# A recommendation tower on one core: layers one group closer to their features, 1 KB scratch rows, table splits that read PSUM, and loads in parts

**Profiler page.** How to read it: one execution, slowest core, us unless ns; L and a number is a source line. 1 busy time by engine, 2 the same in 40 slices (tenths; PEclk the granted TensorE clock), 3 DMA queues, 4 the chain that set the end, 5 groups by cost and what they waited for, 6 DMA issues and landing times.

```text
span 382.2 us, 13200 instructions
## 1 busy us (share of the span) xinstructions
PE 335.4 (88%) x6088; PEld 301.5 (79%) x6088; DVE 184.2 (48%) x90; ACT 124.8 (33%) x215; POOL 259.7 (68%) x275
## 2 busy tenths in 40 slices
PE   0788867686799899999799999999999999999995
PEld 0778757676788789889788898889888898888774
DVE  3899990337442297227532497227824396200000
ACT  2343441242223341334233341324222343324211
POOL 4877877777777777777777777777777777760200
PEclk9999995799899999999899999999999999999999
DMA  7766536944422445126421445125432533250400
GB/s 203 174 166 175 147 80 163 283 153 121 117 73 57 156 114 138 51 58 203 132 73 50 157 122 130 57 57 196 109 101 56 190 82 82 92 175 22 161 17 0
DMA packets 31460, 44.86 MB, mean 117 GB/s; under 512 B 17843, under 2 KB 23219, under 8 KB 31406
## 3 DMA queue, kind: packets, MB, share of 16 engines
q1 hardware_dynamic: 22038, 26.32, 22.9%
q0 software_dynamic: 8576, 17.44, 17.2%
q10 hardware_dynamic: 792, 0.26, 0.4%
HBM read 33.50 MB, written 10.49 MB: 115 GB/s over the span
## 4 chain that ended last, share of the span: by engine, by line
PE 56%; POOL 28%; issue 10%; DMA 3%; DVE 2%; ACT 1%; ACTq 0%; DVEq 0%
POOL rows L324 27%; PE look_ps L354 20%; PE mid_ps L392 10%; PE layer_ps L410 10%; PE layer_ps L419 7%; PE mid_ps L366 5%; PE layer_ps L407 3%; DVE match L523 2%; POOL extra L335 2%; DMA rows<-in_table,index 1%; DMA index<-in_index 1%; PE layer_ps L427 1%; ACT hidden L602 0%; ACT hidden L596 0%; ACTq L216 0%
## 5 line engine op out<-in xcount | busy, mean ns | idle before, releaser
L324 POOL DMA_INDIRECT rows<-in_table,index x256 | 248.2, 970 | 81.8 <-issue 75.0
L523 DVE TENSOR_TENSOR match<-look_ids,row_number_ps 125x2048 fp32r<-125x2048 int16 x76 | 172.6, 2286 | 141.5 <-PE look_ps L354 135.4
L354 PE MATMUL look_ps<-match,table_high 125*128 125x256 f32 x608 | 159.9, 299 | 19.3 <-DVE table_low L531 17.5
L354 PE MATMUL look_ps<-match,table_low 125*128 125x256 f32 x608 | 153.7, 289 | 0.0
L354 PEld LDWEIGHTS look_ps<-match,table_high 125*128 125x128 f32 x608 | 120.7, 198 | 24.0 <-issue 14.3
L354 PEld LDWEIGHTS look_ps<-match,table_low 125*128 125x128 f32 x608 | 120.8, 199 | 0.2 <-issue 0.2
L392 PEld LDWEIGHTS mid_ps<-turned 128*32 128x32 f32 x4096 | 46.3, 111 | 18.1 <-issue 14.5
L392 PE MATMUL mid_ps<-turned 128*32 128x27 f32 x4096 | 55.5, 197 | 4.9 <-ACT turned L580 1.5
L366 PE MATMUL mid_ps<-identity,rows 128*128 128x128 f32 x256 | 42.1, 289 | 16.6 <-DMA rows<-in_table,index 14.0
L565 ACT COPY turned<-look_ps 128x512 f32<-128x512 f32 (+1 forms) x40 | 31.8, 795 | 71.7 <-PE look_ps L354 71.7
L576 ACT COPY turned<-mid_ps 128x512 f32<-128x512 f32 x64 | 42.7, 673 | 26.2 <-PE mid_ps L366 25.8
(11 more groups left out here) (25 smaller groups left out, 52.1 us busy)
## 6 DMA issues: line engine op xcount, KB each, us to landing
scratch<-grams SPq DMA_DIRECT2D x8, 864.0 KB, 3.8
look_ids<-in_look_rows SPq DMA_DIRECT2D x40, 128.0 KB
rows<-in_table,index POOLq DMA_INDIRECT x256
scratch<-grams SPq DMA_DIRECT2D x8, 416.0 KB, 5.1
pairs<-scratch SPq DMA_DIRECT2D x88, 29.2 KB
grams<-in_table SPq DMA_DIRECT2D x4, 448.0 KB
pairs<-in_table SPq DMA_DIRECT2D x3, 448.0 KB
hidden<-in_table SPq DMA_DIRECT2D x3, 448.0 KB
```

Of the source, the lines that this page charges most:

```text
L324: pool.indirect_dma_start(out=rows[j % 2][:, at, :], out_offset=None, in_=tables[GATHERED[at]], in_offset=bass.IndirectOffsetOnAxis(ap=ind ...
L354: last = nc.tensor.matmul(look_ps[pair % 2][:, r % 2, :], part[0:table_rows, r, c, :], match[number % 2][0:table_rows, c, :], start=(c == ...
L523: nc.vector.tensor_tensor(match[number % 2][0:table_rows], look_ids[b][0:table_rows, r % 2].unsqueeze(1).broadcast_to(shape), row_number_p ...
```

**Starting point.**

| what | value |
|---|---|
| median of 3 runs | 383.88 us (383.86 to 384.89) |
| the profiled execution: time, span | 384.17 us, 382.2 us |
| granted TensorE clock, mean | 0.973 |
| TensorE matmuls busy | 335.4 us (88%) |
| GpSimd busy | 259.7 us (68%) |
| VectorE busy | 184.2 us (48%) |
| ScalarE busy | 124.8 us (33%) |
| chain that ended last | PE 56%, POOL 28%, issue 10% |
| scratch stores, issue to landing | 864 KB in 3.8 us, 416 KB in 5.1 us (medians) |

**Reference program.**

```python
e = jnp.stack([tbl_k[ids[:, k]] for k in range(26)], axis=1)         # 2048 x 26 x 128
combined = jnp.concatenate([dense[:, None, :], e], axis=1)           # 2048 x 27 x 128
z = jnp.einsum('bnd,bmd->bnm', combined, combined)[:, triu_i, triu_j]  # 351 pairs of each sample
h = jnp.concatenate([dense, z, dense], axis=1)
h = jnp.maximum(h @ W_top1 + b_top1, 0.0)                            # 607 -> 512
h = jnp.maximum(h @ W_top2 + b_top2, 0.0)                            # 512 -> 256
y = h @ W_top3                                                       # 256 -> 1
```

**Modification.**

- The layers of a group run in the step of the next group, not of the one after it. In the last group, group 6's layers stand between and behind the last gram steps. In the steps a `look` now stands ahead of each of the first transposes.
- The scratch has all four quarters of the samples side by side, 256 bytes each, 1 KB together. A repack stores one quarter in each of four DMAs, in pieces of 256 bytes, and reads each chunk with one DMA of 1 KB rows instead of four of 256 bytes. The repeated columns are written by a second ScalarE copy in each gram step, into a wider `grams`.
- ScalarE copies each raw table into PSUM, in the space of the layers. VectorE's subtraction for the low part reads it from there. The raw buffer is free once it is copied.
- The weights and the dense features come in parts, behind gram steps 1, 2 and 3 and the first repack.

Cut to its core (the renaming of the layers' PSUM tile, `mid_order`, the stores of y and ScalarE's order of evictions in the steps, which follows TensorE's, are left out):

```diff
-        grams = sbuf("grams", [P, FEATURES, IN_QUAD])
+        grams = sbuf("grams", [P, WIDTH, IN_QUAD])
...
-        scratch = nc.dram_tensor("scratch", (QUADS, ROW, WIDTH, IN_QUAD), fp32).ap()
+        scratch = nc.dram_tensor("scratch", (ROW, WIDTH, QUADS, IN_QUAD), fp32).ap()
...
-        layer_ps = [psum(f"layer_ps{b}", [P, 2, N]) for b in range(2)]
+        layer_ps = psum("layer_ps", [P, 2, 2, N])
         row_number_ps = psum("row_number_ps", [P, PARTS])
+        raw_ps = layer_ps[0:table_rows].rearrange("p h o n -> p (h o n)")
...
-        SCRATCH_DMAS = 2 * 16
-        PAIRS_DMAS = CHUNKS * QUADS * 16
+        SCRATCH_DMAS = QUADS * 16
+        PAIRS_DMAS = CHUNKS * 16
...
         def load_pairs(eng, g, c, signal):
-            for s in range(QUADS):
-                first = s * ROW * WIDTH + c * CHUNK_I * (WIDTH + 1) + 1
-                skewed = bass.AP(scratch.tensor, first * IN_QUAD,
-                                 [[(WIDTH + 1) * IN_QUAD, CHUNK_I], [IN_QUAD, SHIFTS], [1, IN_QUAD]])
-                eng.dma_start(pairs[0:CHUNK_ROWS, g % 2, c, s * IN_QUAD:(s + 1) * IN_QUAD], skewed).then_inc(signal, 16)
+            first = c * CHUNK_I * (WIDTH + 1) + 1
+            skewed = bass.AP(scratch.tensor, first * N, [[(WIDTH + 1) * N, CHUNK_I], [N, SHIFTS], [1, N]])
+            eng.dma_start(pairs[0:CHUNK_ROWS, g % 2, c, :], skewed).then_inc(signal, 16)
...
-                after(sp, tables_split, r - RAWS + 1)
+                after(sp, raw_copied, r - RAWS + 1)
...
                 after(sp, pairs_in, PAIRS_DMAS * g)
-                flat = scratch.rearrange("s i j x -> (s i) j x")
-                sp.dma_start(flat[:, 0:FEATURES], grams[:]).then_inc(scratch_in, 16)
-                sp.dma_start(flat[:, FEATURES:WIDTH], grams[:, 0:SHIFTS]).then_inc(scratch_in, 16)
+                for s in range(QUADS):
+                    sp.dma_start(scratch[:, :, s], grams[s * ROW:(s + 1) * ROW]).then_inc(scratch_in, 16)
...
             sp.wait_ge(gram_done, 1)
             load_look_ids(2, 0)
-            sp.dma_start(dense[:, N:], dense_t[:, N:]).then_inc(dense_rest_in, 16)
             load_look_ids(2, 1)
             sp.dma_start(w1_dense_sum[:], w1_dense[:, 0, :]).then_inc(w1_dense_in, 16)
             sp.dma_start(w1_dense_second, w1_dense[:, 1, :]).then_inc(w1_dense_in, 16)
+            sp.wait_ge(gram_done, 2)
             load_look_ids(2, 2)
+            sp.dma_start(dense[:, N:2 * N], dense_t[:, N:2 * N]).then_inc(dense_second_in, 16)
             sp.dma_start(w1_pairs_sb[0:CHUNK_ROWS], w1_pairs).then_inc(weights_in, 16)
             sp.dma_start(b1_sb[:], b1).then_inc(weights_in, 16)
+            sp.wait_ge(gram_done, 3)
             sp.dma_start(w2_sb[:], w2).then_inc(weights_in, 16)
             sp.dma_start(b2_sb[:], b2).then_inc(weights_in, 16)
             sp.dma_start(w3_sb[:], w3).then_inc(weights_in, 16)
@@ -290,15 +293,16 @@
                 if g + 1 < groups:
                     load_look_ids(g + 1, 3)
                 repack(g - 1)
+                if g == 1:
+                    sp.dma_start(dense[:, 2 * N:], dense_t[:, 2 * N:]).then_inc(dense_rest_in, 16)
...
             for g in range(1, groups - 1):
+                gram(g - 1, 0)
+                look(g, 6)
+                if g >= 2:
+                    layer3(g - 2)
+                turn(g, 0)
+                gram(g - 1, 1)
+                look(g, 7)
+                turn(g, 1)
+                gram(g - 1, 2)
+                look(g, 8)
+                turn(g, 2)
+                gram(g - 1, 3)
+                if g not in EXTRA:
+                    look(g, 9)
+                turn(g, 3)
+                look(g + 1, 0)
+                if g in EXTRA:
+                    turn_extra(g)
+                look(g + 1, 1)
+                turn(g, 4)
+                look(g + 1, 2)
+                look(g + 1, 3)
+                turn(g, 5)
+                look(g + 1, 4)
+                if g == 3:
+                    pe.wait_ge(dense_rest_in, 16)
                 if g == 2:
-                    pe.wait_ge(dense_rest_in, 16)
+                    pe.wait_ge(dense_second_in, 16)
+                if g == 1:
                     pe.wait_ge(weights_summed, 1)
                     pe.wait_ge(weights_in, WEIGHT_DMAS)
-                gram(g - 1, 0)
-                turn(g, 0)
-                look(g, 6)
-                if g >= 2:
-                    layer1(g - 2, 0)
-                    layer1(g - 2, 1)
-                gram(g - 1, 1)
-                turn(g, 1)
-                look(g, 7)
-                if g >= 2:
-                    layer1(g - 2, 2)
-                    layer1(g - 2, 3)
-                gram(g - 1, 2)
-                turn(g, 2)
-                look(g, 8)
-                if g >= 2:
-                    layer2(g - 2)
-                gram(g - 1, 3)
-                turn(g, 3)
-                if g in EXTRA:
-                    turn_extra(g)
-                else:
-                    look(g, 9)
-                if g >= 2:
-                    layer3(g - 2)
-                turn(g, 4)
-                look(g + 1, 0)
-                look(g + 1, 1)
-                turn(g, 5)
-                look(g + 1, 2)
+                layer1(g - 1, 0)
+                layer1(g - 1, 1)
                 turn(g, 6)
-                look(g + 1, 3)
+                layer1(g - 1, 2)
+                layer1(g - 1, 3)
+                look(g + 1, 5)
                 turn(g, 7)
-                look(g + 1, 4)
-                look(g + 1, 5)
+                layer2(g - 1)
 
             g = groups - 1
-            for k in range(STEPS):
+            gram(g - 1, 0)
+            look(g, 6)
+            layer3(g - 2)
+            turn(g, 0)
+            for k in range(1, STEPS):
                 gram(g - 1, k)
+                look(g, AHEAD + k)
                 turn(g, k)
-                look(g, AHEAD + k)
-            layer1(g - 2, 0)
-            layer1(g - 2, 1)
             gram(g, 0)
-            layer1(g - 2, 2)
-            gram(g, 1)
             turn(g, 4)
             turn(g, 5)
+            gram(g, 1)
+            layer1(g - 1, 0)
             turn(g, 6)
+            layer1(g - 1, 1)
             turn(g, 7)
-            layer1(g - 2, 3)
             gram(g, 2)
-            layer2(g - 2)
+            layer1(g - 1, 2)
             gram(g, 3)
-            layer3(g - 2)
-            for g in (groups - 2, groups - 1):
-                for o in range(L1):
-                    layer1(g, o)
-                layer2(g)
-                layer3(g)
+            layer1(g - 1, 3)
+            layer2(g - 1)
+            layer3(g - 1)
+            for o in range(L1):
+                layer1(g, o)
+            layer2(g)
+            layer3(g)
...
             def split_low(r):
-                dve.wait_ge(tables_high, r + 1)
-                nc.vector.tensor_tensor(table_low[0:table_rows, r].rearrange("p c d -> p (c d)"), raw[r % RAWS],
+                dve.wait_ge(raw_copied, r + 1)
+                nc.vector.tensor_tensor(table_low[0:table_rows, r].rearrange("p c d -> p (c d)"), raw_ps,
                                         table_high[0:table_rows, r].bitcast(fp32).rearrange("p c d -> p (c d)"),
                                         ALU.subtract).then_inc(tables_split, 1)
...
             for g in range(2, groups):
                 for r in range(looks_of(g)):
                     matches(g, r)
+                    if g == 2 and r == 1:
+                        dve.wait_ge(w1_dense_in, 2 * 16)
+                        nc.vector.tensor_tensor(w1_dense_sum[:], w1_dense_sum[:], w1_dense_second,
+                                                ALU.add).then_inc(weights_summed, 1)
...
+            def copy_raw(r):
+
+                after(act, tables_split, r)
+                nc.scalar.copy(raw_ps, raw[r % RAWS]).then_inc(raw_copied, 1)
...
-                nc.scalar.copy(grams[:, :, k * IN_STEP:(k + 1) * IN_STEP],
-                               mid_ps[gram_number(g, k) % 3][:, 0:IN_STEP * FEATURES].rearrange(
-                                   "p (x j) -> p j x", j=FEATURES)).then_inc(mid_out, 1)
+                of_step = mid_ps[gram_number(g, k) % 3][:, 0:IN_STEP * FEATURES].rearrange(
+                    "p (x j) -> p j x", j=FEATURES)
+                nc.scalar.copy(grams[:, 0:FEATURES, k * IN_STEP:(k + 1) * IN_STEP], of_step)
+                nc.scalar.copy(grams[:, FEATURES:WIDTH, k * IN_STEP:(k + 1) * IN_STEP],
+                               of_step[:, 0:SHIFTS]).then_inc(mid_out, 1)
...
-            for r in range(RAWS):
-                split_high(r)
+            split_high(0)
+            copy_raw(0)
+            split_high(1)
+            copy_raw(1)
+            split_high(2)
             for r in range(AHEAD):
                 if r % 2 == 1:
                     take_look(0, r // 2)
@@ -620,9 +639,12 @@
                 split_high(r + RAWS)
                 if r > 0:
                     take_turned(0, r - 1)
```

(127 more changed lines are left out.)

**Outcome.** Slower: a run takes 11.8% more time than it did.

The changed kernel takes 428.93 us (median; 427.99 to 432.16) against 383.88 us before: 1.118 times as long, with a 95% interval of 1.112 to 1.125. Its profiled execution has a span of 426.1 us. The forecast was 376.5 us.

The account below looks back on a forecast made before the run. It took GpSimd's gathers and TensorE as nearly level bounds. Last gram step 347.5 + repack 13 + last layers 15.5 gave span 376, with 2 outside 378; earlier gathers may give 2 more, so 376.5 us, range 371 to 382.5.

Parts of the forecast that it names:

- The splits: GpSimd's gather issues beside ten splits: 0.76 us each, 7.6 us together, expected gone, so GpSimd ends near 334.6 us.
- The 1 us that the copy was to put ahead of the first look: At the opening, the copy of the raw table into PSUM was to put about 1 us before the first look.
- The near layers: Group 0's layers fill TensorE's early waits for gathers: 10 us of idle time won, last gram step near 347.5 us.
- The other side that was named: 256-byte pieces slow each repack; layer1 waits 2 us in every group, 6 at the end: 387 us; slower given 0.10.
- The end: After the last gram step at 347.5 us: exposed repack 13 us, last layers 15.5 us, giving a span of 376 us.
- the term of 13 us: The exposed last repack: copy, four stores with 256-byte pieces and three short loads, estimated at 13 us.

**Why the prediction was wrong.**

The change made the kernel 45 us slower because layer1 was put closer behind the gram steps than a repack is long. Each group's products go to DRAM and back (the repack), and in groups 1 to 5 that takes 15.6 to 16.4 us from the first store to the pairs' landing. With its layers in the next group's step, TensorE stood at layer1, the first layer, after 11.5 to 14.0 us and waited, 3.4 us in the mean, and then worked for a while at the lower clock. With the layers one group later again, and all else of the change but the loads in parts kept, the kernel took 384.3 us. With only the waits of groups 1 to 5 taken away, by reading the pairs of the group before, it took 397.4 us. That is 31.6 of the 45 us; the other 13 were lost at the end. The prediction had expected 376.5 us, a gain of 7.

**The splits: right in mechanism, with the gain too large.** The prediction said that a split which reads two SBUF tiles holds GpSimd back by 0.76 us, ten times. In the kernel before, eight gather issues of 1.63 to 1.99 us stand beside the ten splits, 6.4 us above the usual 0.945 us together. In the changed kernel, with one operand in PSUM, no issue behind the first exceeds 0.96 us. This part alone on the kernel before gives 379.1 us, 4.3 us less than that kernel beside it. GpSimd ended 6.0 us earlier there, not 7.6, and not all of it reached the end. The Trainium skill ("SBUF — State Buffer", section "SBUF: two separate sides") says that a VectorE operation with two SBUF inputs and a GpSimd operation that reads SBUF lock each other out of a shared pair of ports; the traces agree, 1.71 us against 0.94, for an issue that takes its row numbers from `index` in SBUF. The 1 us that the copy was to put ahead of the first look did not show: the first look began at 9.92 us before and at 9.94 after.

**The near layers: this step failed.** The prediction let them win 10 us in the opening and charged nothing in the steady groups. Both sizes were wrong. The opening did gain, since the second repack began at 123.5 instead of 130.0 us, but it began at 124.6 us with the layers one group later, so the near layers brought about 1 us of that and not 10. In both orders group 0's first two layers are done by then; they only stand elsewhere. And from the second to the sixth the repacks came 47 to 48 us apart instead of 41 to 45. Two things were overlooked in the steady groups. First, the length of the old repack could be read in the profile before: the issue of the last of its twelve loads ended 14.3 us behind the first store, and its landing comes on top. It had cost nothing because TensorE came to the layer1 that needed it only 19.9 to 22.8 us behind the first store (groups 1 to 4). With a landing of 3.4 us, as the changed kernel shows it, I estimate the old repack at 17.7 us, so the slack was only 2 to 5 us. The move took 7 to 11 us. Secondly, a wait costs more than its own length: without the five waits of together 16.8 us the kernel is 31.6 us faster (28.4 us between the two traces), and 9.8 us of that is shorter busy time of TensorE for the same matmuls. Six layer1 matmuls take 2.77 us behind a wait of 4.3 us, at 1.2 GHz, and 1.46 us elsewhere.

**The other side that was named** had the right wait and the wrong cause and size: 2 us in each group and 6 us at the end, put down to the stores' 256-byte pieces, 387 us in all. It had layer1 about 16 us behind the gram steps, where TensorE came after 11.5 to 14.0 us. The pieces do slow the stores (the loads start 10.6 us behind the first store, and 8.3 us with long pieces), but three loads of 1 KB rows instead of twelve give back 7 us of issue. With the old order of dimensions and near layers the kernel took 451.8 us. So with near layers the layout is worth 23 us. With the layers one group later, the layout and the second ScalarE copy that it needs cost 5.2 us, the difference of 384.3 us with them and 379.1 us with the splits alone. In the two traces nearly all of that lies behind the last gram copy, which comes only 0.6 us later (349.5 and 348.9 us): the last group's layer1 waits 1.4 us for its pairs, and six matmuls behind it take 2.42 instead of 1.46 us. The Trainium skill ("Perfetto Trace Analysis", section "DMA Instruction — HWDGE (DVE, Sync)") says that the end which the profile reports for a DMA is that of issuing it, not of moving the data; in this trace the last load's issue ended at 231.48 us and TensorE was released at 234.88. A sum from issue times alone comes out short by 3.4 us here.

**The end: the term of 13 us was near, its surroundings were not.** From the last gram copy to the last group's layer1 it took 15.2 us, and the last layers took 17.7 instead of 15.5 us: behind the wait of 7.4 us the granted clock was 0.50 for 4 us. The last gram step was forecast for 347.5 us and came at 393. (The terms given for it, 353.5 less 10 plus 5 us, make 348.5.) Even without the steady waits it came at 366 us, some 17 us behind the kernel with the splits alone. Up to the repack of group 5 the two had been level (292.7 and 294.0 us), so all of this arose in the last two groups, and only about 5 us of it is layer1 work put ahead. The rest stands in the trace as 11 us of waits between 339 and 361 us (2.9 us that the profile puts down to issue in the middle of a gram step, 2.7 us for `grams`, which the previous repack was still storing, 3.5 us for the pairs, 2 us for evictions), and the slow clock behind them. That the reordered last groups cause these waits, and how they divide the remaining difference, was read from the trace and not tested by a run.

**What to carry to other kernels.**

Before a consumer is moved closer to its producer, measure the whole round trip that lies between them, from the first store to the landing of the last load, also where it is hidden today; here some 17.7 us stood inside 19.9 us, and moving layer1 by 7 us or more was too much. Compare it with the time at which the engine will stand at the consumer, not with the work that you hope to fill. And price a wait of TensorE with the slow matmuls that follow it: here taking away 16.8 us of waits took away 9.8 us of busy time as well.

**What the runs showed of the hardware.**

- Four stores of 320 KB in pieces of 256 bytes held SyncE's queue for 5.3 to 7.1 us, where stores of the same quarters in long pieces held it for 2.3 to 3.8 us and two stores of whole tiles for under 1 us in most groups.
- Behind the longest steady wait for the pairs, 4.3 us, TensorE worked at 1.2 GHz (a granted clock of 0.50) for about 4 us, and without the waits the stretch from 200 to 250 us had a granted clock of 1.00.
- An fp32 subtraction on VectorE takes 1.22 us for 125x1024 elements with both operands in SBUF and with one in PSUM. Moving the operand cost VectorE nothing here and took gather issues of 1.63 to 1.99 us back to 0.94 us. The ten copies into PSUM cost ScalarE 8.6 us of busy time (124.8 and 133.4 us).
